# Constant matmuls into an unread bank while the experts are chosen

## What was changed

A helper issues bf16 matmuls of two constant tables (37 x 128 weights, 296 columns) into a PSUM bank that nobody reads in this stage. TensorE runs three of them after each link of VectorE's chain (14 after the links ahead of the two longest ones), 14 after the tile marks are placed, 12 and 14 around the row numbers, and 8 ahead of the first transposition of layer 0's experts. In program order they stand ahead of the rank, origin and expert matmuls. Nothing is removed.

```diff
+RANK_STEPS, PLACE_STEPS = 11, 26
+STEP_WORK = {6: 14, 7: 14}
...
+        def idle_work(b, n):
+
+            for _ in range(n):
+                T.matmul(bank[b][:, 0:HH * Q], selq_sb[:, :], causal_sb[:, :], start=True, stop=True)
...
             @part("tensor")
             def _(pe):
+                pe.wait_ge(lge, base + NT)
+                for k in range(RANK_STEPS):
+                    pe.wait_ge(step, k + 1)
+                    idle_work(3, STEP_WORK.get(k, 3))
                 pe.wait_ge(chosen, 1)
 
                 T.matmul(rank_b[0:W, 0:NT * E], tri_bf[:, :], ohs, start=True, stop=False,
...
                 T.matmul(count_b[:, 0:NT * E], ones_bf[:, :], ohs, start=True, stop=True).then_inc(ranked, 1)
 
+                for k in range(RANK_STEPS + 1, PLACE_STEPS):
+                    pe.wait_ge(step, k + 1)
+                    idle_work(3, 3)
+                pe.wait_ge(placed, 1)
+                idle_work(3, 14)
                 pe.wait_ge(marked, 1)
                 pe.wait_ge(pool_marked, 1)
                 for k in range(NK):
...
                 mm.then_inc(found, 1)
+                idle_work(3, 12)
+                pe.wait_ge(indexed, 1)
+                idle_work(3, 14)
...
                     mm.then_inc(m2, 1)
+                if L == 0:
+                    idle_work(7, 8)
                 turn(0, 0)
```

## What the kernel has to compute

```python
h = tok(x)                                     # patches @ W + class token + positions
h = h + L0_attn(layernorm(h))                  # 16 heads, causal
logits = clip(layernorm2(layernorm(h)) @ router_w.T)
topk_p, topk_i = top_k(clip(softmax(logits)), 2)
for eid in range(8):                           # gate is 0 for experts not chosen
    gate, up = split((xf * dense_gate[:, eid:eid + 1]) @ gate_up_w[eid].T, 2)
    out = out + (silu(gate) * up) @ down_w[eid].T
h = h + layernorm(h) + out
h = h + L1_attn(layernorm(h)); h = h + L1_ffn(layernorm(h))   # second layer
```

## Where the time went without the edit

| | |
|---|---|
| time, median of 3 | 601.98 us |
| profiled execution: its time, its span | 602.49 us, 600.7 us |
| TensorE busy | 505.3 us (84%) |
| VectorE busy | 333.5 us (56%) |
| GpSimd busy | 315.7 us (53%) |
| ScalarE busy | 232.2 us (39%) |
| mean granted TensorE clock | 0.903 of full speed |

### Profiler output for the unedited kernel

How to read it: one execution, slowest core, us unless ns; L and a number is a source line. 1 busy time by engine, 2 the same in 40 slices (tenths; PEclk the granted TensorE clock), 3 DMA queues, 4 the chain that set the end, 5 groups by cost and what they waited for, 6 DMA issues and landing times.

```text
span 600.7 us, 10978 instructions
## 1 busy us (share of the span) xinstructions
PE 505.3 (84%) x3070; PEld 295.9 (49%) x3071; DVE 333.5 (56%) x897; ACT 232.2 (39%) x515; POOL 315.7 (53%) x517
## 2 busy tenths in 40 slices
PE   6599979989894169999999991867799899789996
PEld 5484434469674123434444440433344897645654
DVE  0136767975777843334334331788799356464533
ACT  0003445745443024333433430323566345654441
POOL 0016976877574023334434411457685477468884
PEclk9799988999955569999999997899799599899999
DMA  4369800000011201111111101240000000000000
GB/s 164 110 232 420 348 1 2 0 1 0 9 35 43 71 27 37 45 35 43 37 43 35 45 26 54 71 148 12 1 1 1 2 0 1 2 0 24 15 23 21
DMA packets 15189, 32.78 MB, mean 55 GB/s; under 512 B 4056, under 2 KB 9159, under 8 KB 14006
## 3 DMA queue, kind: packets, MB, share of 16 engines
q1 hardware_dynamic: 13046, 26.62, 12.6%
q0 software_dynamic: 2112, 5.79, 3.1%
HBM read 27.05 MB, written 5.36 MB: 54 GB/s over the span
## 4 chain that ended last, share of the span: by engine, by line
PE 62%; DVE 12%; issue 8%; POOL 8%; DMA 4%; SPq 3%; ACT 2%; DVEq 1%; POOLq 0%; ACTq 0%
PE psum L1528 19%; PE psum L1557 10%; PE psum L610 6%; PE psum L751 6%; PE psum L315 4%; PE psum L731 4%; PE psum L1537 3%; PE psum L480 3%; SPq L258 2%; DMA scr<-expert_outputs 2%; PE psum L828 2%; PE psum L1518 2%; DVE work L574 2%; POOL rstd L410 2%; DVE work L555 2%
## 5 line engine op out<-in xcount | busy, mean ns | idle before, releaser
L1528 PE MATMUL psum<-w_gu,work 128*64 (+1 forms) x264 | 129.2, 614 | 3.3 <-ACT work L1339 2.1
L1528 PE MATMUL psum<-scr,work 128*64 128x512 f32 x176 | 86.6, 616 | 0.0
L1303 POOL DMA_INDIRECT expert_outputs<-work,dst_u x22 | 34.7, 1576 | 72.0 <-DVE work L1411 72.0
L555 POOL TENSOR_TENSOR work<-work,headmask_sb 128x296 f32<-128x296 f32 x66 | 53.3, 836 | 21.8 <-ACT work L525 21.8
L1557 PE MATMUL psum<-w_dn,work 128*64 (+1 forms) x264 | 63.4, 383 | 0.8 <-ACT work L1364 0.8
L1528 PEld LDWEIGHTS psum<-w_gu,work 128*64 128x64 f32 (+1 forms) x264 | 37.4, 154 | 53.0 <-issue 48.7
L480 PE MATMUL psum<-wqkv_sb,work 128*111 128x512 f32 (+1 forms) x176 | 62.2, 499 | 0.3 <-ACT work L439 0.3
L1364 ACT ACTIVATE work<-psum 128x512 f32<-128x512 f32 (+1 forms) x33 | 19.1, 578 | 101.0 <-PE psum L1537 101.0
L610 PE MATMUL psum<-work 128*37 128x296 f32 x264 | 54.4, 455 | 2.4 <-DVE work L555 2.4
L406 POOL TENSOR_TENSOR veps<-mv,epsv 111x1 f32<-111x1 f32 x22 | 9.6, 435 | 73.8 <-DVE mv L351 73.2
L716 POOL TENSOR_TENSOR work<-v_all,imgmask_sb 111x256 f32<-111x256 f32 x66 | 38.5, 613 | 17.6 <-PE psum L751 17.6
(11 more groups left out here) (176 smaller groups left out, 1020.9 us busy)
## 6 DMA issues: line engine op xcount, KB each, us to landing
w_gu<-gate_up SPq DMA_DIRECT2D x9, 1024.0 KB, 14.0
w_dn<-down SPq DMA_DIRECT2D x9, 512.0 KB, 15.4
w_gu<-patches SPq DMA_DIRECT2D x11, 333.0 KB, 3.0
scr<-expert_outputs SPq DMA_DIRECT2D x10, 222.0 KB
wqkv_sb<-wqkv SPq DMA_DIRECT2D x2, 768.0 KB, 6.0
expert_inputs<-scr SPq DMA_DIRECT2D x11, 111.0 KB
out<-work SPq DMA_DIRECT2D x10, 111.0 KB
w_gu<-tok_w SPq DMA_DIRECT2D x2, 384.0 KB, 3.8
```

The costliest lines, as they stand in the source:

```text
L555: ins = eng.tensor_tensor(b4[:, b, first:HH, :], k3[:, b, :].unsqueeze(1).broadcast_to([128, n_, Q]), headmask_sb[:, first:HH].unsqueeze(2 ...
L1303: pool.indirect_dma_start(ys_d[:, :], bass.IndirectOffsetOnAxis(dst_u[:, i:i + 1], 0), yv[s], None).then_inc(ys[s], 16)
L1528: mm = T.matmul(b_[r0:r0 + HR, :], xT[s][:, c * R + r0:c * R + r0 + HR], w_, start=c == 0, stop=c == 1)
```

## Measured

The edit cost 2.4% of the run time.

The changed kernel took 616.22 us (median of 4 runs, 615.4 to 617.98) against 602.33 us for the kernel before: 1.0239 times the time, 95% interval 1.018 to 1.0299. It is 13.9 us slower.

The account below looks back on a forecast made before the run. VectorE's small steps were taken to bound logits to gather, TensorE the first expert tile. About 3 us gained against ranks 3.2 us late summed to about zero: 602.5 us, range 598.5 to 607.

Parts of the forecast that it names:

- if the clock rises 4.9 us after the start: Added matmuls ahead of the ranks: 20 done by the rise, the other 35 need 4.3 us, ranks 3.2 us late.
- The prediction's sum: Logits to first expert tile: about 3 us gained at full clock against ranks 3.2 us late, about zero.
- the rival: Clock stays at 0.50 under all added queues: 618 us; slower by over 1% had chance 0.16.
- The price of one added matmul: Each added matmul of 296 columns: estimated 0.25 us at half clock, 0.12 us at full.
- strongest way to slower: Clock stays at 0.50; ranks, origin and first tile each come late, together some 16 us: 618 us.
- about 3 us gained at full clock: Earlier clock rise: 2.45 us off the first expert tile's products and 0.6 us off the rank products.
- The fear that the gaps around the origin products would drop the clock again: Short gaps around the origin products may make the clock fall again, giving back the first tile's 2.5 us.

## Looking back

### Why the prediction was wrong

**The main cause.** The added matmuls stand ahead of the rank, origin and first expert products in TensorE's order, and at half clock they take longer than the steps that they were to fill. They made 36.2 us of queue, of which 16.43 us fell on the chain from the logits to the first transposition (39.38 us in place of 22.95). Elsewhere the profiled execution was 1.9 us shorter; by the medians the kernel lost 13.9 us. With the groups cut so that each fits into its step at half clock the time was 601.85 us against 601.22 for the kernel before, and the stretch 22.83 us.

**The step that failed: "if the clock rises 4.9 us after the start".** The prediction's sum let the clock rise under the added work as it rises under the first expert tile's products. Under the added work it did not rise at all: 55 matmuls without a gap took 13.72 us at a granted clock of 0.50. The matmuls use 37 rows of operands, the expert products 128. The same stream of 296 columns over 111 rows raised the clock within 195 to 200 us, some 3 to 8 us after its first matmul, and gave 602.21 us; over 37 rows of the same ones the clock stayed at 0.50, and it gave 618.34 us. Both streams were busy for 5.00 of 5 us from 195 to 200 us. The number of rows, then, and not the busy time, parted them; over 37 rows the values made no difference, and mask tables over 111 rows were not run. The Trainium skill, "TensorE: Matmul & The Clock Gate", section "What's actually happening", says that the gate follows "how busy the PE has been recently". The 111-row stream agrees with that, at 1.00 from 200 us on; the 37-row stream differs, if busy is read as the profile's busy share: it stood at 0.50 in windows that are busy for 5.00 of 5 us, and the measurement decides.

**A row that was given too little weight.** The prediction itself named a stretch of the kernel before in which TensorE was busy for 5.00 of 5 us at 0.50. It used this for the rival and not for the sum, and gave slower by over 1% a chance of 0.16. In the kernel before the same busy share of 5.00 of 5 us stood beside 0.50 from 165 to 170 us and beside 1.00 from 230 to 235 us, so the share alone could not promise a rise.

**What held.** The price of one added matmul, 0.25 us at half and 0.12 us at full clock, measured 0.249 us (13.72 / 55) and 0.127 us (in the 111-row stream 22 back to back took 2.94 us and 12 took 1.67, so ten more took 1.27). The prediction's strongest way to slower, that the clock stays at 0.50 and the three queues together cost some 16 us, is what happened: 7.73, 4.72 and 3.98 us, together 16.43, with 616.22 us measured for its 618. It had the outcome but not the reason, the 37 rows.

**The sum of the likeliest case, on its own condition.** The prediction's sum set 3.2 us of queue ahead of the ranks against about 3 us gained at full clock. Where the clock did rise, that balance of about zero came out (602.21 us against 601.22): the 111-row stream put the ranks 9.06 us after the first step (200.84 - 191.78) in place of 6.27, 2.8 us late where 3.2 were forecast; from the ranks to the copy of the origins it gained 0.5 us, so that the whole stretch lost 2.15 us, and the first tile's products gave back 2.6 us. The fear that the gaps around the origin products would drop the clock again did not come true there: 1.00 in every window from 200 us to the first tile.

**Not settled.** With only the queue ahead of the ranks taken out, the stretch lost 8.76 us and the kernel only 2.5 us (603.71 us): in its profile the second layer's attention ran at a granted clock of 0.98 in place of 0.86, and from the last write of expert outputs to the end it took 230.45 us in place of 237.13. The other profiles show one or the other of these two courses, and not what picks one.

### What to carry to other kernels

In these runs added matmuls over 37 rows never raised TensorE's clock and the same over 111 rows did. So give work that is to raise it as many rows of operands as the real products have, and read the granted clock under it before its counts are set. Size each group for the clock that it meets, here 0.50; a group that outlasts its step is a queue ahead of the next real matmul. And price the gain first: here a full clock gave back 2.6 us in the first tile and 0.5 us between the ranks and the origins, hardly more than the 2.8 us that its own queue took even when the clock rose.

### What the runs showed of the hardware that was not expected

- bf16 matmuls of 128 weight columns and 296 columns over 37 rows, back to back for 13.72 us, left the granted clock at 0.50; the same over 111 rows raised it to 1.00. No number of rows in between was run.
- The granted clock of the second layer's attention was 0.86 to 0.88 over 71 us in three profiled executions and 0.98 in three others, and the way from the issue of the last write of expert outputs to the end was 230.4 us with 0.98 and 235.6 to 237.4 us without. Differences of 1% in the total can hide in a stage that the edit does not touch.
